# Attention scores in two fp32r parts on 32-row groups, and the feed-forward part in plain fp32 inside the loop

**Profiler page.** The page is one execution under the profiler, slowest core; times in us unless marked ns, Lnnn a source line. Parts: engine busy times, 40 slices in busy tenths (PEclk is TensorE's granted clock), DMA queues, the critical chain, the costliest instruction groups (busy, mean ns, idle before and its releaser), DMA issues.

```text
span 149.6 us, 2926 instructions; the slowest of 8 cores (142.3 to 149.6 us)
## 1 busy us (share of the span) xinstructions
PE 130.9 (88%) x1134; PEld 62.6 (42%) x1134; DVE 106.0 (71%) x157; ACT 96.2 (64%) x145; POOL 66.5 (44%) x105
## 2 busy tenths in 40 slices
PE   6854789967997879989989999999989999999992
PEld 2243638935584723423522322322323322323991
DVE  5438728512899689589669979989989986371562
ACT  3033650153964577789698898889988989996000
POOL 8100000845661992892894591760896922000000
PEclk9999555579999999999999999999999999999999
DMA  5899991740009990001001001001201001011102
GB/s 87 105 308 330 316 340 57 246 105 0 0 4 338 197 360 21 4 0 37 0 4 35 0 4 35 0 0 39 70 0 39 0 0 37 4 35 53 41 16 70
DMA packets 9741, 12.49 MB, mean 83 GB/s; under 512 B 1136, under 2 KB 7040, under 8 KB 9472
## 3 DMA queue, kind: packets, MB, share of 16 engines
q1 hardware_dynamic: 9296, 11.84, 26.0%
q10 hardware_dynamic: 432, 0.47, 1.4%
HBM read 9.41 MB, written 2.89 MB: 82 GB/s over the span
## 4 chain that ended last, share of the span: by engine, by line
PE 60%; ACT 18%; issue 7%; DMA 7%; DVE 5%; SPq 1%; ACTq 1%; POOL 1%
PE psum L955 17%; ACT probs L587 10%; PE psum L904 9%; PE psum L928 9%; DMA res<-x 7%; PE psum L940 6%; PE psum L978 5%; PE psum L861 4%; PE psum L832 4%; DVE unit_max L733 3%; ACT q_stack L579 3%; PE psum L819 2%; PE psum L797 2%; ACT gu L554 1%; ACT gate L553 1%
## 5 line engine op out<-in xcount | busy, mean ns | idle before, releaser
L733 DVE TENSOR_REDUCE unit_max<-psum 128x2 f32<-128x1024 f32 (+1 forms) x75 | 76.3, 1062 | 11.1 <-PE psum L904 10.7
L587 ACT ACTIVATE probs<-psum 128x1024 f32<-128x1024 f32 (+1 forms) x73 | 64.2, 922 | 7.2 <-PE psum L928 6.4
L955 PE MATMUL psum<-probs,v_aug 128*32 128x256 f32 x512 | 40.7, 391 | 0.5 <-ACT probs L587 0.3
L904 PE MATMUL psum<-k_stack,q_stack 51*128 51x512 bf16 x128 | 29.4, 380 | 4.7 <-ACT probs L587 3.5
L928 PE MATMUL psum<-q_stack,k_stack 51*128 51x512 bf16 x128 | 25.2, 386 | 0.2
L955 PEld LDWEIGHTS psum<-probs,v_aug 128*32 128x32 f32 x512 | 10.1, 108 | 18.1 <-issue 14.2
L928 PEld LDWEIGHTS psum<-q_stack,k_stack 51*128 51x128 bf16 x128 | 6.3, 92 | 25.5 <-issue 14.4
L904 PEld LDWEIGHTS psum<-k_stack,q_stack 51*128 51x128 bf16 x128 | 8.8, 94 | 15.8 <-ACT probs L587 11.8
L425 POOL CAST neg_parts<-neg_max 128x8 bf16<-128x8 f32 x8 | 1.7, 218 | 28.7 <-DVE neg_max L740 28.7
L409 POOL TENSOR_TENSOR w_gu_low<-gu,w_gu_high 128x512 fp32r<-128x512 f32 x8 | 10.0, 1282 | 2.8 <-ACT w_gu_high L558 2.8
L553 ACT ACTIVATE gate<-psum 128x256 f32<-128x256 f32 x10 | 3.8, 383 | 10.5 <-PE psum L940 7.4
(11 more groups left out here) (100 smaller groups left out, 162.0 us busy)
## 6 DMA issues: line engine op xcount, KB each, us to landing
gu<-wgu SPq DMA_DIRECT2D x10, 256.0 KB, 8.6
w_dn<-wdn SPq DMA_DIRECT2D x1, 1280.0 KB, 6.6
res<-x SPq DMA_DIRECT2D x4, 256.0 KB, 8.8
xn<-weights_by_expert SPq DMA_DIRECT2D x1, 1024.0 KB, 5.3
heads_out<-heads SPq DMA_DIRECT2D x8, 128.0 KB, 1.7
q_stack<-q_stacks SPq DMA_DIRECT2D x6, 96.0 KB, 3.8
k_stack<-k_stacks SPq DMA_DIRECT2D x12, 48.0 KB, 3.3
spread_all<-spread SPq DMA_DIRECT2D x1, 384.5 KB, 7.5
```

The source lines that it names most:

```text
L587: act.activation(probs[:, i % PSLOTS, part * BLK:(part + n) * BLK], psum[:, bank:bank + n, :].rearrange("p b n -> p (b n)"), ACT.Exp, scal ...
L733: nc.vector.tensor_reduce(unit_max[:, g % 2, a * OT + qt, part:part + n, kh], psum[:, bank:bank + n, :], AX.X, ALU.max).then_inc(max_done, 1)
L904: last = nc.tensor.matmul(pb((PLACE["max", m] + e) % RING), q_stack[rows, p, t, a, qt * P:(qt + 1) * P], k_stack[rows, p, kh * BLK:(kh + 1 ...
L955: last = nc.tensor.matmul(pb(COLLECT)[h * VW:(h + 1) * VW, 0:OWN], v_aug[:, v // 2 * 2 + e, kt, :], probs[:, i % PSLOTS, h * OWN:(h + 1) * ...
```

**Timings so far.**

| | us |
|---|---|
| median of 3 runs | 147.84 |
| lowest and highest | 147.58, 147.84 |
| span of the profiled execution (slowest core, core 3) | 149.6 |
| spans of the other cores in it | 142.3 to 145.1 |
| PE busy | 130.9 (88%) |
| VectorE busy | 106.0 (71%) |
| ScalarE busy | 96.2 (64%) |
| GpSimd busy | 66.5 (44%) |

**Task.**

```python
xn = _layernorm(x, axis=-1)                       # x: (2, 1024, 256)
x = x + attention(xn) + ffn(xn)

# attention: 32 query heads, 8 key/value heads, D = 8, rotary Q and K
scores = jnp.einsum('bqhd,bkhd->bhqk', Q, K) / math.sqrt(D)
probs = jax.nn.softmax(scores, axis=-1)
out = jnp.einsum('bhqk,bkhd->bqhd', probs, V).reshape(b, s, H * D) @ Wo.T

# ffn: a shared expert of 2 x 128 wide and 8 routed experts of 128, top 2 of 8
shared = jax.nn.silu(xf @ shared_gate) * (xf @ shared_up) @ shared_down
gated = jax.nn.silu(jnp.einsum('nd,edf->enf', xf, w_gate))
up = jnp.einsum('nd,edf->enf', xf, w_up)
y = jnp.einsum('enf,efd->end', gated * up, w_down)
routed = jnp.einsum('ne,end->nd', combine, y)     # combine: the two largest softmax weights
```

**Change tried.** Scores are contracted on 26 rows instead of 51: Q and K have two fp32r parts (three products) in place of three bf16 parts (six products), and four groups of heads lie side by side on the 32-row quadrants, so that the stacks hold two sets instead of four. The spread matrices are made on the chip by GpSimd. Pairs of banks rotate over banks 0 to 5, and single tiles use bank 6. All ten gate and up tiles are plain fp32, six among the first maxima and four in loop steps 0 to 12; the plain fp32 down projection runs in pieces in turns 3 and 4 of the loop. The key spread follows the value projections directly, with no feed-forward tile ahead of it. The rounding and splitting of weights, tokens and hidden values goes.

```diff
-QPART = (0, 0, 0, 1, 2, 1)
-KPART = (2, 1, 0, 0, 0, 1)
+QUADS = 2
+IN_QUAD = KV // QUADS
+SQ = P // IN_QUAD
+MR = 2
+QPART = (0, 0, 1)
+KPART = (1, 0, 0)
...
-RING = 7
-COLLECT = RING
+PAIRS = 3
+SINGLE, COLLECT = 2 * PAIRS, 2 * PAIRS + 1
...
-K_SPREAD = [0, 1, 6, 7]
+K_SPREAD = [6, 7, 2, 3]
...
+FFN_AT = {0: (6, 0), 1: (6, 1), 3: (7, 0), 4: (7, 1), 8: (8, 0), 9: (8, 1), 11: (9, 0), 12: (9, 1)}
+DOWN_AT = {3: 0, 4: 1}
+DOWN_PIECES = [(0, 2), (2, 4), (4, 6), (6, 8), (8, FT)]
...
-        if m % 2 == 1 and ffn < FT:
-            jobs.append(("ffn", ffn))
+        if m % 2 == 1:
+            jobs += [("half", 2 * ffn), ("half", 2 * ffn + 1)]
             ffn += 1
...
-        if i % KT == KT // 2 and ffn < FT:
-            jobs.append(("ffn", ffn))
-            ffn += 1
+        if i in FFN_AT:
+            m, w = FFN_AT[i]
+            jobs.append(("half", 2 * m + w))
+        if i // KT in DOWN_AT and i % KT < len(DOWN_PIECES):
+            jobs.append(("down", DOWN_AT[i // KT] * len(DOWN_PIECES) + i % KT))
...
+    for kind, n in JOBS:
+        if kind in ("max", "score"):
+            at = 2 * (pairs % PAIRS)
+            pairs += 1
+        elif kind == "out":
+            at = 2 * n
+        elif kind == "half":
+            at = COLLECT if n // 2 < FIRST_HALF_TILES and n // 2 % 2 else SINGLE
+        elif kind in ("turn", "comb", "down"):
+            at = SINGLE
...
-        w_gu_low = sb("w_gu_low", [P, FT, KE, 2, P], F32R)
-        w_gu_high = sb("w_gu_high", [P, FT, KE, 2, P], F32R)
...
-        parts = sb("parts", [P, 2, 3, BLK], BF16)
-        q_stack = sb("q_stack", [P, PAIRS, 2, 2, OWN], BF16)
-        k_stack = sb("k_stack", [P, PAIRS, S], BF16)
+        parts = sb("parts", [P, 2, 2, BLK], F32R)
+        q_stack = sb("q_stack", [P, QUADS, 2, 2, OWN], F32R)
+        k_stack = sb("k_stack", [P, QUADS, S], F32R)
+        spread = sb("spread", [P, 2, 2, 2, P], F32R)
...
-                link(pool.tensor_copy(part[:, :, :, 0], neg))
-                link(pool.tensor_tensor(rest, neg, part[:, :, :, 0], ALU.subtract))
-                link(pool.tensor_copy(part[:, :, :, 1], rest))
-                pool.tensor_tensor(part[:, :, :, 2], rest, part[:, :, :, 1], ALU.subtract).then_inc(neg_split, 1)
+                link(pool.tensor_copy(own[:, :, :, 0], neg_max[:, h, :, :]))
+                pool.tensor_tensor(own[:, :, :, 1], neg_max[:, h, :, :], own[:, :, :, 0].bitcast(F32), ALU.subtract
+                                   ).then_inc(neg_split, 1)
...
             project_k()
+            pe.wait_ge(spread_set, 8)
+            for part in range(2):
+                spread_part(0, part)
+            pe.wait_ge(qk_read, 2)
             for t in range(OT, NT):
                 values(t)
-            pe.wait_ge(qk_read, 2)
-            gate_up_plain(0)
-            for part in range(3):
-                spread_part(0, part)
+            pe.wait_ge(qk_read, 4)
             pe.wait_ge(q0_kept, 1)
-            gate_up_plain(1)
-            pe.wait_ge(qk_read, 4)
-            pe.wait_ge(v_kept, 2)
-            pe.wait_ge(gu_kept, 1)
-            for part in range(3):
+            for part in range(2):
                 spread_part(1, part)
...
                 for e in range(2):
-                    rows = slice(e * SH, e * SH + ROWS_USED)
-                    free_bank(pe, ("score", i), e)
-                    last = nc.tensor.matmul(pb((PLACE["score", i] + e) % RING), k_stack[rows, p, kt * P:(kt + 1) * P],
-                                            q_stack[rows, p, t, :, :].rearrange("r a s -> r (a s)"), start=True, stop=True)
+                    rows = slice(quadrant(v, e), quadrant(v, e) + ROWS_USED)
+                    last = nc.tensor.matmul(pb(BANK["score", i] + e), k_stack[rows, quad, kt * P:(kt + 1) * P],
+                                            q_stack[rows, quad, t, :, :].rearrange("r a s -> r (a s)"), start=True, stop=True)
...
+            def gate_up(m, w):
+                if w == 0:
+                    pe.wait_ge(w_gu_in[m], 16)
+                    free_bank(pe, ("ffn", m))
+                for k in range(KE):
+                    last = nc.tensor.matmul(pb(BANK["ffn", m])[:, w * OWN:(w + 1) * OWN], wgu_in_place[:, m, k, w, :],
+                                            xnT[:, k, 0:OWN], start=(k == 0), stop=(k == KE - 1))
...
+            def down(t, piece):
...
+                for m in range(*DOWN_PIECES[piece]):
+                    last = nc.tensor.matmul(pb(SINGLE)[:, 0:E], gu[:, m, 0, t * P:(t + 1) * P], w_dn[:, m, :],
+                                            start=(m == 0), stop=(m == FT - 1))
...
-                for m in range(FT):
-                    high, low = [h(m, m + 1)[:, 0, t * P:(t + 1) * P] for h in (hid_high, hid_low)]
-                    w_high, w_low = [w(m, m + 1)[:, 0, :] for w in (w_dn_high, w_dn_low)]
-                    for n, (ht, wt) in enumerate(((high, w_high), (high, w_low), (low, w_high))):
-                        nc.tensor.matmul(pb(PLACE["out", t] % RING)[:, 0:E], ht, wt, start=(m == 0 and n == 0), stop=False)
```

More of the change, by code:

```diff
@@ L101, in build_jobs, with build_banks, ffn_attention @@
             jobs.append(("values", i - LAG))
-        if i % KT == KT // 2 and ffn < FT:
-            jobs.append(("ffn", ffn))
-            ffn += 1
+        if i in FFN_AT:
[3 more added lines that the diff above has]
+            jobs.append(("down", DOWN_AT[i // KT] * len(DOWN_PIECES) + i % KT))
     return jobs + [("out", t) for t in range(OT)]
 JOBS = build_jobs()
[L109 to L133, removed]
+FIRST_HALF_TILES = LEAD // 2
+def build_banks():
+    bank, before, last, pairs = {}, {}, {}, 0
+    for kind, n in JOBS:
[8 more added lines that the diff above has]
+            at = SINGLE
+        else:
+            continue
+        use = {"half": ("ffn", n // 2), "down": ("down", n // len(DOWN_PIECES))}.get(kind, (kind, n))
+        if use in bank:
+            continue
+        bank[use], before[use], last[at] = at, last.get(at), use
+    return bank, before
+BANK, BEFORE = build_banks()
+def ffn_attention(nc, x, wqk, wvr, wo, wgu, wdn, tables, out):
     ctx = ExitStack()
@@ L241, in ffn_attention, with free_bank, quadrant @@
             sem("inverted"), sem("divided"), sem("o_ready"), sem("o_done"), sem("out_sent"))
[L243 to L252, removed]
-                eng.wait_ge(q1_kept, 1)
[L254 to L273, removed]
+        def free_bank(eng, use):
+            owner = BEFORE[use]
+            if owner is not None:
+                kind, n = owner
+                done, each = {"max": (max_done, 1), "score": (score_done, 1), "turn": (rows_kept, 2), "ffn": (gu_kept, 1),
+                              "comb": (comb_kept, 1), "down": (down_kept, 1)}[kind]
+                eng.wait_ge(done, each * (n + 1))
+            elif BANK[use] == 0:
+                eng.wait_ge(v_kept, 2)
+            elif BANK[use] == 2:
+                eng.wait_ge(k1_kept, 1)
+            elif BANK[use] == 4:
+                eng.wait_ge(q1_kept, 1)
+            else:
+                eng.wait_ge(k0_kept, 1)
+        def quadrant(v, e):
+            return (place_of(v)[2] * 2 + e) * SQ
         block = ctx.enter_context(nc.Block())
@@ L280, in _ @@
                 sp.dma_start(res[:, c * CT:(c + 1) * CT, :], x[:, c * CT:(c + 1) * CT, :]).then_inc(x_in[c], 16)
-            at = P + EXP * EXP
+            first = P + SQ + 1
+            at = first + EXP * EXP
             sp.dma_start(rot_q[:, :, :], tables[:, at:at + 2 * OWN].rearrange("p (c s) -> p c s", c=2)
@@ L285, in _ @@
                          ).then_inc(rot_k_in, 16)
[L286 to L290, removed]
+            sp.dma_start(earlier[:, :], tables[:, first:at]).then_inc(earlier_in, 16)
+            for m in range(FT):
+                sp.dma_start(wgu_in_place[:, m, :, :, :], wgu[:, m, :, :, :]).then_inc(w_gu_in[m], 16)
@@ L300, in rows_of @@
-            def rows_of(stacks, g, first, last):
+                sp.dma_start(to, parts[:, r, part, :].bitcast(F32).unsqueeze(1).to_broadcast(to.shape)
+                             ).then_inc(stored[r], 16)
+            def rows_of(stacks, g):
                 by_block = stacks.rearrange("(c f) j b s -> c (f j b) s", f=KV * HALF)
[L303 to L308, removed]
@@ L310, in load_k, with load_q @@
-            def load_k(p):
+                return by_block[:, g * SR:(g + 1) * SR, :].rearrange("c r s -> r c s")
+            def load_q():
+                for e in range(IN_QUAD):
+                    to = q_stack[e * SQ + MR:e * SQ + ROWS_USED, 1, :, :, :].bitcast(F32)
+                    sp.dma_start(to.rearrange("r t a s -> r (t a) s"), rows_of(q_stacks, IN_QUAD + e)).then_inc(q_in, 16)
+            def load_k():
                 for half in range(2):
-                    for e in range(2):
-                        to = k_stack[e * SH + MR:e * SH + ROWS_USED, p, half * BLK:(half + 1) * BLK]
+                    for e in range(IN_QUAD):
```

(148 more changed lines are left out.)

353 lines of the change are left out of this document (128 added, 225 removed).

**Predicted.** The prediction took TensorE to bound the loop and summed 147.8 - 6.0 - 0.6 + 3.8 + 8.6 - 0.3 - 3.3 = 150.0 us. Its range was 145.5 to 154.0 us, with a chance of 0.68 for slower.

**After the run.** Slower: a run takes 12.5% more time than it did.

| | before | after |
|---|---|---|
| median | 147.84 us | 166.35 us |
| lowest and highest (4 runs each) | 147.58, 148.45 | 165.58, 167.82 |
| span of the profiled execution, slowest core | 149.6 us | 163.8 us |
| span of core 0 in it | 144.9 us | 162.2 us |

The ratio is 1.1255, 95% interval 1.1191 to 1.1318: 18.5 us slower, where 150.0 us was predicted.

What follows compares the result with a forecast made beforehand.

Steps and rivals of the forecast that it cites:

- TensorE bounds the loop: Loop: one turn of 10.50 us holds 10.13 us of TensorE's work, with VectorE at 9.64 and ScalarE at 9.29 behind.
- The earlier start, minus 6.0 us: Prologue: without two plain tiles and part of the K split, first maxima start at 31.4 us instead of 37.43: minus 6.0.
- The first maxima, minus 0.6 us: First twelve maxima: still bound by VectorE's reductions; whole bank pairs and no split in GpSimd's queue give perhaps minus 0.6 us.
- Gate and up, plus 3.8 us: Gate and up tiles: plain 1.75 us against 1.64 for fp32r; two more in the loop plus dearer form add 3.8 us.
- Down, plus 8.6 us: Down projection: ten plain fp32 matmuls take some 4.3 us; two of these go into an already full loop, plus 8.6 us.
- The tail, minus 0.3 us: Tail: both L978 groups leave, but the last head's memory trip is not shortened, so only 0.3 us is returned.
- Scores near 0.32 us a pair, no term: Score matmuls: a pair should stay near 0.32 us with 26 rows of fp32r, so nothing was added to the sum.
- Slack, minus 3.3 us: Loop turns: each idles 0.4 us and pays for split maxima; new work fills some, pairs remove some, together minus 3.3 us.

**Why the prediction was wrong in size: several terms of the sum failed.**

The main cause of the 18.5 us is that TensorE, whose work nearly filled a turn of the loop, was given more of it there. Two items of about equal weight make up most of it. One is the plain fp32 down projection inside turns 3 and 4: with it put back behind the loop alone, three turns of the loop fell from 42.65 to 34.18 us, by 8.5, and the kernel from 166.35 to 160.64, by 5.7 to 6.3 us, since the tail grew by 2.5. The other is the scores in fp32r: with two bf16 parts on the same quadrants the kernel took 159.91 us, 6.4 to 6.9 less, and the turns free of feed-forward work took again what they took before the change. Third is a wait for the single bank ahead of one tile: with the tiles' banks swapped, 163.08 us, 2.5 to 3.3 less. The three together took 151.59 us, 14.0 to 14.8 less, where the sum of the three gains is 15.4 to 15.7.

The direction was forecast rightly, and for the reason given, work added to a full loop. The steps that failed most are the one that gave the fp32r scores no term at all, worth 6.4 us or more, and the one that took the first maxima to get 0.6 us shorter, where they got 3.4 to 5.0 longer. Point by point:

- **TensorE bounds the loop.** Right for the turns with added work: TensorE was busy for all of a turn of 15.51 us, while VectorE's and ScalarE's work stood at 9.96 and 9.91 us against 9.66 and 9.36 before. For a turn without it this is less sure: with bf16 scores and no feed-forward work TensorE was recorded busy for 9.70 us only, and the turn still took 10.51.
- **The earlier start, minus 6.0 us.** Right mechanism: no tile stands ahead of the key spread. Measured -4.4 us on core 0 (31.87 to 27.46), and -5.0 in the mean of the eight cores (32.4 to 27.5), counted to VectorE's first reduction. The start at 37.4 us on which the term rested was that of the core that had just spent some 15 us at half clock, its first tile of 3.73 us included; by the same count that core stood at 37.9 and the other seven at 30.5 to 33.3.
- **The first maxima, minus 0.6 us.** Wrong sign: +5.0 on core 0, 1.65 of it a stretch at half clock that in the kernel before lay in turn 0, and +3.35 between cores at full clock. They were taken to be bound by VectorE, whose reductions take 1.2 us for each of twelve units. But two pairs and one plain tile take TensorE 2.59 us (from 33.19 to 35.78 us) against 2.36 us for the two reductions, so TensorE bounds the stretch as soon as its pairs and tiles get dearer; and in the middle it waited 1.38 us for the single bank. Swapping banks took 1.7 us off the stage on a core at full clock.
- **Gate and up, plus 3.8 us.** The price of a tile was too low: 1.92 us, and 2.12 in two halves of 1.06, not 1.75. The tile that it was scaled from, recorded at 1.99 us, had run at the full clock already (1.00 from 33 to 36 us), so nothing was to be taken off but the overlap with the next. Turns 0 and 1 grew by 4.0 us on core 0 and by 5.4 between cores at full clock, of which about 3.2 and 4.6 stay with all three edits, and the first maxima by another 1.4.
- **Down, plus 8.6 us.** Too low as a gross price: the matmuls took 10.6 us there, 1.06 for every two, since between other work they take 0.53 each and in a row of ten 0.45. The working was not what it said either: 3.78 us for 30 products, scaled by 1.75 to 1.64 like the tile, is 4.0 us and not 4.3. The turns grew by 8.5 us for them, because 2.1 us fell into room that the turns had; the forecast had booked such room separately, under slack, so that 8.6 against 8.5 is in part luck.
- **The tail, minus 0.3 us.** Right: -0.24 on core 0, -0.75 in the mean of the eight. The 7.4 us of down projection that left it had been hidden behind the last head's trip through memory.
- **Scores near 0.32 us a pair, no term.** This step failed outright. The argument was that fp32r products of 256 columns on all 128 rows follow one another every 0.14 us, 1.64 for twelve. On 26 rows of two quadrants a 512-column pair occupies 0.43 us, against 0.31 in bf16 on the same rows. With two pairs a step in six turns and one in the others, that is 0.8 us a full turn; with what it adds elsewhere, the run in bf16 puts it at 6.4 over the kernel. The rate of a format on the full array was carried over to row groups unmeasured.
- **Slack, minus 3.3 us.** Over-rated. The 2.1 us of room that the down pieces found were there, and 2.2 us likewise with bf16 scores (40.29 us for turns 2 to 4 with the pieces and 31.85 without, 8.4 for the same 10.6 us of matmuls); the part that whole pairs of banks were to bring was not. A turn held 10.13 us of TensorE's work in 10.50, and a turn with whole pairs of banks and bf16 scores still takes 10.51: its TensorE is recorded busy for 9.70 us, VectorE for 9.56. Which of the waits between the three engines sets the 10.5 us was not taken apart.

On core 0 the forecast's +2.2 us and the measured +17.3 differ by 15.1: start 1.6, first maxima 5.6, turns 0 and 1 0.2 (4.0 for 3.8), turns 2 to 4 2.4 (11.0 for 8.6), turns 5 to 7 1.9, the tail 0.1, and the slack 3.3 that the stages already hold.

On the pieces between other work the Trainium skill, TensorEngine Tiling (Array Packing), Key Properties, says that changing the tiling mode drains TensorE. The trace is in line with it: ten of these matmuls take 4.53 us in a row and 5.3 us as five pieces between values on 32-column groups and scores on quadrants; what else the neighbours cost them is not parted. The same section says that tiles work independently of each other. The run with both matmuls of a pair on one quadrant agrees, with 1.12 us for four matmuls against 0.66 on two quadrants. In bf16 the same four on two quadrants need 0.54 (43.66 to 44.20 us in the timeline of the kernel with all three edits); bf16 on one quadrant was not run.

Open: why an fp32r matmul on 26 rows takes 0.28 us when its neighbours share its quadrant was not taken apart. The plain fp32 form was not tried against three fp32r products inside the loop, so what the form costs in the first maxima and turns 0 and 1, and what the two tiles moved there from the prologue, is not parted; together they are some 4.7 us on core 0 with the three edits in place, and 6.0 between cores at full clock.

**What to carry to other kernels.**

When an engine is recorded busy for 96% of a turn and its neighbours for 90%, count added work at nearly its full length (four fifths of it here) and expect little from tidying waits; work hidden in a tail behind a memory round trip is free there and is paid for when it moves into the loop. Price a matmul in the format, on the row group and between the neighbours that it will have. When one core of eight is late, take stage times from a typical core as well, and ask of both in which stage its half clock fell: here it moved 1.3 us of turn 0 and 1.65 of the first maxima from one row of the table to another.

**What the runs showed of the hardware.**

- fp32r matmuls of 26 rows by 512 columns: 0.28 us each on one quadrant, 0.17 on two; in bf16 on two 0.14 (0.54 for four). A score pair and a maxima pair on four quadrants in fp32r: 0.43 us for the four (95.60 to 96.03).
- Plain fp32, 128 rows by 256 columns: 0.45 us each in a row of ten, 0.53 in pieces of two; three fp32r products take 0.38 (3.78 for 30).
- The same gap of 1.38 us on TensorE was followed by half clock on cores 0 and 4 (tiles of 3.49 and 3.45 us) and not on the other six (1.96 to 1.97).
- With all score work on one quadrant at a time the granted clock was 0.50 over 20 us in which TensorE was recorded busy for 20.00: a full busy row is no sign of the full clock. Nor is it a sign of a full engine: a turn recorded busy for 11.16 of 11.30 us still took in part of the added matmuls.
